# Down projection of the last image from split operands in the buffers of attention

### What does this kernel compute?

```python
h = concat(cls, patches(x) @ W_lin.T + b_lin, txt)          # 32 x 325 tokens x 192
h = h + attention(layernorm(h))                             # 12 heads of 16, causal, with c_proj
n = layernorm(h)
p = sigmoid(n @ router_w + routing_bias)                    # 3 experts, the best 2 kept, weights sum to 1
out = h + ffn_shared(n) + sum_e weight_e(p) * ffn_e(n)
# ffn(n) = (silu(n @ gate) * (n @ up)) @ down, 192 -> 384 -> 192, all in fp32
```

### What was edited?

In the last turn, ScalarE copies h of each unit into a high part of type fp32r (`h_last(k, 0)`), beginning two units behind the tanh, and the down weights in three pieces of four units (behind the tanh of units 1, 3 and 5). GpSimd subtracts the high parts from the fp32 values to get the low parts. All of it goes into the buffers of attention, weights with high and low part side by side. `last_down` then multiplies, for the shared network and the first two experts: in tiles of 128 tokens, high h with both parts of the weights (384 columns) and low h with the high part (192 columns), which leaves two halves of 192 columns in PSUM that VectorE adds one after the other; in the tile of 70 tokens, three products of 192 columns into one accumulator. The last expert's two tiles of 128 tokens stay in fp32. The first product waits for h of ten units, three high and three low parts of h, and all three pieces of the weights.

The diff, without the lines that declare the five new semaphores:

```diff
@@ -97,6 +97,9 @@
 POOL_SPLITS = (1,)
 LOW_BEHIND = {2: (2, 0), 3: (2, 1), 5: (3, 0), 6: (3, 1)}
 FIRST_SCORE_UNIT = 3
+W_LAST_UNITS = UNITS // 3
+LAST_BANK = (6, 4, 2)
+W_LAST_BEHIND = {1: 0, 3: 1, 5: 2}
 EARLY_SCORES, EARLY_BANK = 2, [4, 6]
 EARLY_PAIRS = EARLY_SCORES // 2
 TURNS_AT = [(0, 1), (2,), ()]
...
@@ -356,6 +364,40 @@
             a, c = outer(b + 1)
             bank = ((PROJ_BANK, XT_BANK, YT_BANK, PROJ_BANK) if A else (a, c, PROJ_BANK, a))[e]
             return ps[0:TILE_COLS[t], bank + t // 2, (t % 2) * DIM:(t % 2 + 1) * DIM]
+        def flat(tile, at, n):
+            return shaped(tile[:], [[1, n]], at)
+        def w_last(u, part):
+            return flat((kt, qt, qt_up)[u // W_LAST_UNITS], u % W_LAST_UNITS * 2 * DIM + part * DIM, DIM)
+        def w_last_both(u):
+            return flat((kt, qt, qt_up)[u // W_LAST_UNITS], u % W_LAST_UNITS * 2 * DIM, 2 * DIM)
+        def w_last_piece(j, part):
+            return shaped((kt, qt, qt_up)[j][:], [[2 * DIM, W_LAST_UNITS], [1, DIM]], part * DIM)
+        def h_last(u, part):
+            n = part * UNITS + u
+            for tile, at, count in ((qk_split, 0, 7), (xt, 0, 4), (yt, 0, 4), (wa_hi, 0, 2), (wa_lo, 0, 2), (wb, 0, 2),
+                                    (kt, (PAIRS - 1) * COLS, 1), (qt, (PAIRS - 1) * COLS, 1), (qt_up, (PAIRS - 1) * COLS, 1)):
+                if n < count:
+                    return flat(tile, at + n * COLS, COLS)
+                n -= count
+        def last_accumulator(e, t):
+            c = TILE_COLS[t]
+            if t == TILES - 1:
+                return ps[0:c, e % 2, 0:DIM]
+            if e == FFNS - 1:
+                return ps[0:c, LAST_BANK[0], t * DIM:(t + 1) * DIM]
+            return ps[0:c, LAST_BANK[e] + t, 0:2 * DIM]
         def y_wide(b):
@@ -907,6 +949,31 @@
                     last.then_inc(down_done.sem, 1)
+            def last_down(e, t):
+                b, cols, acc = BATCH - 1, tile_cols(t), last_accumulator(e, t)
+                if t == 0:
+                    pe.wait_ge(h_ready.sem, h_ready.at(b, min(UNITS, UNITS - 2 + e)))
+                    pe.wait_ge(s_h_last_high, CHUNKS * (e + 1))
+                    pe.wait_ge(s_h_last_low, CHUNKS * (e + 1))
+                    pe.wait_ge(s_w_last_low, 3)
+                if e == FFNS - 1 or e == 2 and t == TILES - 1:
+                    pe.wait_ge(summed.sem, summed.at(b, 4 if e == FFNS - 1 and t == TILES - 1 else 2))
+                for c in range(CHUNKS):
+                    u, first, last = CHUNKS * e + c, c == 0, c == CHUNKS - 1
+                    if t == TILES - 1:
+                        mm(acc, h_last(u, 0)[:, cols], w_last(u, 0), first, False)
+                        mm(acc, h_last(u, 0)[:, cols], w_last(u, 1), False, False)
+                        done = mm(acc, h_last(u, 1)[:, cols], w_last(u, 0), False, last)
+                    elif e == FFNS - 1:
+                        done = mm(acc, ht[:, u, cols], w_down_s[:, u, :], first, last)
+                    else:
+                        mm(acc, h_last(u, 0)[:, cols], w_last_both(u), first, False)
+                        done = mm(acc[:, 0:DIM], h_last(u, 1)[:, cols], w_last(u, 0), False, last)
+                if t:
+                    done.then_inc(down_done.sem, 1)
             def turn(i, D, L, A, F):
                 b1, b2, b3 = i + 1, i, i - 1
                 for k in range(UNITS):
@@ -942,9 +1009,10 @@
                     pe.wait_ge(route_seen.sem, route_seen.at(b3, 1))
                     down(0, 2, b3)
                 else:
-                    for t in range(TILES):
-                        down(0, t, b3, A)
-                    pe.wait_ge(h_ready.sem, h_ready.at(b3, UNITS))
+                    for e in range(FFNS):
+                        for t in range(TILES):
+                            last_down(e, t)
+                    return
                 if A:
                     y_to_cols(b2, F)
                 if L:
@@ -1167,6 +1235,17 @@
                 nc.scalar.activation(route[:, 7], route[:, 0], ACT.Exp, scale=-1.0).then_inc(route_exp.sem, 1)
+            def last_h_high(k):
+                act.wait_ge(h_ready.sem, h_ready.at(BATCH - 1, k + 1))
+                copy(h_last(k, 0), ht[:, k, :]).then_inc(s_h_last_high, 1)
+            def last_w_high(j):
+                copy(w_last_piece(j, 0), w_down_s[:, j * W_LAST_UNITS:(j + 1) * W_LAST_UNITS, :]).then_inc(s_w_last_high, 1)
             def turn(i, D, L, A, F):
                 b1, b2, b3 = i + 1, i, i - 1
                 for k in range(UNITS):
@@ -1183,6 +1262,10 @@
                             keep_q(g, b2)
                     if i == 1 and k in SPLIT_BEHIND:
                         ffn_high(SPLIT_BEHIND[k])
+                    if not A and k >= 2:
+                        last_h_high(k - 2)
+                    if not A and k in W_LAST_BEHIND:
+                        last_w_high(W_LAST_BEHIND[k])
                     if not A and k == LONE_ROUTER_UNIT:
                         keep_logits(b3)
                     if not A and k == LONE_ROUTER_UNIT + 2:
@@ -1197,6 +1280,9 @@
                             last = scaled(wide[:, t, DIM:WIDE], h0[:, b1, t, P:DIM], rstd, t)
                         if k == UNITS - 1:
                             last.then_inc(n1_applied.sem, 1)
+                if not A:
+                    for k in range(UNITS - 2, UNITS):
+                        last_h_high(k)
                 if A:
                     for g in range(GROUPS):
                         if g == 2:
@@ -1383,7 +1469,26 @@
                                         ALU.subtract).then_inc(early_low.sem, 1)
+            def last_h_low(k):
+                pool.wait_ge(s_h_last_high, k + 1)
+                nc.gpsimd.tensor_tensor(h_last(k, 1), ht[:, k, :], f32(h_last(k, 0)), ALU.subtract).then_inc(s_h_last_low, 1)
+            def last_w_low(j):
+                pool.wait_ge(s_w_last_high, j + 1)
+                nc.gpsimd.tensor_tensor(w_last_piece(j, 1), w_down_s[:, j * W_LAST_UNITS:(j + 1) * W_LAST_UNITS, :],
+                                        f32(w_last_piece(j, 0)), ALU.subtract).then_inc(s_w_last_low, 1)
             def turn(i, D, L, A, F):
+                if not A:
+                    for k in range(UNITS):
+                        last_h_low(k)
+                        if k in W_LAST_BEHIND:
+                            last_w_low(W_LAST_BEHIND[k])
+                    return
                 if A and i > 1:
                     for part in range(2):
                         start_double_q(part, i)
@@ -1487,6 +1592,31 @@
                         last = v.scalar_tensor_tensor(out=o[0:c, t, :], in0=d, scalar=route[0:c, 6, t, e - 1:e],
                                                       in1=o[0:c, t, :], op0=ALU.mult, op1=ALU.add)
                 last.then_inc(summed.sem, 1)
+            def last_sum(n):
+                b, e = BATCH - 1, n // 2
+                dve.wait_ge(down_done.sem, down_done.at(b, n + 1))
+                if n == 0:
+                    dve.wait_ge(stored.sem, stored.at(b - 1, 32))
+                if n == 2:
+                    dve.wait_ge(pick_chain.sem, pick_chain.at(b, 7))
+                if e:
+                    dve.wait_ge(summed.sem, summed.at(b, n - 1))
+                tiles = ((0, 1), (2,))[n % 2]
+                halves = 2 if n % 2 == 0 and e < FFNS - 1 else 1
+                for half in range(halves):
+                    if half:
+                        dve.wait_ge(s_half_summed, e + 1)
+                    for t in tiles:
+                        c = TILE_COLS[t]
+                        d = last_accumulator(e, t)[:, half * DIM:(half + 1) * DIM]
+                        last = v.scalar_tensor_tensor(out=o[0:c, t, :], in0=d,
+                                                      scalar=route[0:c, 6, t, e - 1:e] if e else 0.5,
+                                                      in1=o[0:c, t, :] if e or half else h1[0:c, t, :],
+                                                      op0=ALU.mult, op1=ALU.add)
+                    last.then_inc(s_half_summed if half < halves - 1 else summed.sem, 1)
             def first_sum(b):
@@ -1695,6 +1825,14 @@
                     last = v.scalar_tensor_tensor(out=route[:, 6], in0=route[:, 5], scalar=0.5, in1=total,
                                                   op0=ALU.mult, op1=ALU.mult)
                 last.then_inc(pick_chain.sem, 1)
+            def add_up(n, b, A):
+                if A:
+                    sum_up(n, b)
+                else:
+                    last_sum(n)
             def turn(i, D, L, A, F):
@@ -1733,8 +1871,8 @@
                     for h in range(2):
                         keep_low(h, xt[:, 2 * h + 1, :], xt[:, 2 * h, :], XT_BANK + h, xt_hi, b1, xt_lo)
                 if F:
-                    sum_up(0, b3, A)
-                    sum_up(1, b3, A)
+                    for n in range(2):
+                        add_up(n, b3, A)
                 if A:
```

(13 more changed lines are left out.)

### What did one profiled run look like?

The page is one execution under the profiler, slowest core; times in us unless marked ns, Lnnn a source line. Parts: engine busy times, 40 slices in busy tenths (PEclk is TensorE's granted clock), DMA queues, the critical chain, the costliest instruction groups (busy, mean ns, idle before and its releaser), DMA issues.

```text
span 239.8 us, 4601 instructions; the slowest of 8 cores (236.2 to 239.8 us)
## 1 busy us (share of the span) xinstructions
PE 227.4 (95%) x1757; PEld 202.1 (84%) x1757; DVE 160.5 (67%) x445; ACT 122.9 (51%) x253; POOL 80.7 (34%) x129
## 2 busy tenths in 40 slices
PE   4799999989999999999999999999999999999994
PEld 1768979869898887999978879999888798999994
DVE  6047999948659864799855548898555466566752
ACT  2034969766738874543857844547666313232200
POOL 7020207013947740263395511633755102000000
PEclk9999999999999999999999999999999999999999
DMA  6999604101550000000340000002400000100001
GB/s 135 292 317 308 238 1 127 44 3 33 137 198 0 0 3 1 3 0 0 92 120 0 4 0 4 0 0 88 123 0 3 3 0 0 46 0 0 3 0 42
DMA packets 7029, 14.18 MB, mean 59 GB/s; under 512 B 1484, under 2 KB 4832, under 8 KB 6880
## 3 DMA queue, kind: packets, MB, share of 16 engines
q1 hardware_dynamic: 5984, 11.89, 15.8%
q0 software_dynamic: 1024, 2.00, 3.5%
HBM read 8.89 MB, written 1.00 MB: 41 GB/s over the span
## 4 chain that ended last, share of the span: by engine, by line
PE 78%; DVE 7%; ACT 6%; DMA 4%; issue 2%; POOL 1%; POOLq 0%; DVEq 0%; ACTq 0%
PE ps L528 73%; PE ps L532 4%; DMA once<-in_first 3%; DMA qt_up<-qt_up 2%; ACT probs L1120 1%; ACT wide L1100 1%; DVE qk_split L1584 1%; PE ps L852 1%; ACT qt_up L1091 1%; ACT qt L1091 1%; DVE stats L1504 1%; POOL rstd L1352 1%; DVE rotated L1578 1%; ACT once L1108 1%; ACT wf L1091 1%
## 5 line engine op out<-in xcount | busy, mean ns | idle before, releaser
L528 PE MATMUL ps<-xt,wf 128*128 128x326 f32 (+1 forms) x480 | 81.6, 326 | 1.1 <-ACT qt_up L1091 0.7
L528 PEld LDWEIGHTS ps<-xt,wf 128*128 128x128 f32 (+1 forms) x480 | 68.8, 188 | 7.7 <-issue 4.2
L528 PE MATMUL ps<-w_down_s,ht 128*128 128x192 f32 (+1 forms) x288 | 49.6, 328 | 0.0
L528 PEld LDWEIGHTS ps<-w_down_s,ht 128*128 128x128 f32 (+1 forms) x288 | 44.3, 174 | 1.8
L1461 DVE SCALAR_TENSOR_TENSOR once<-once,ps 128x326 f32<-128x326 f32 x48 | 23.6, 492 | 30.9 <-ACT once L1108 30.8
L1120 ACT ACTIVATE probs<-ps 128x792 f32<-128x792 f32 (+1 forms) x48 | 31.4, 668 | 15.3 <-PE ps L528 14.9
L1108 ACT ACTIVATE once<-ps 128x326 f32<-128x326 f32 x48 | 21.2, 442 | 26.2 <-PE ps L528 26.0
L1468 DVE TENSOR_TENSOR ht<-once,ps 128x326 f32<-128x326 f32 x48 | 23.8, 495 | 1.6
L1344 POOL TENSOR_TENSOR probs<-probs,const 128x512 f32<-128x512 f32 x17 | 20.2, 1190 | 11.2 <-ACT probs L1120 11.1
L1100 ACT ACTIVATE wide<-h,rstd 128x192 f32<-128x192 f32 (+1 forms) x30 | 14.4, 520 | 11.2 <-POOL rstd L1356 11.2
L528 PE MATMUL ps<-qt,kt 128*128 128x198 f32 (+4 forms) x72 | 16.9, 272 | 1.3 <-ACT probs L1120 0.8
(11 more groups left out here) (137 smaller groups left out, 380.7 us busy)
## 6 DMA issues: line engine op xcount, KB each, us to landing
ht<-in_w_ffn SPq DMA_DIRECT2D x2, 768.0 KB, 10.2
raw_apart<-in_w_ffn SPq DMA_DIRECT2D x2, 768.0 KB, 14.1
kt<-kt SPq DMA_DIRECT2D x16, 81.5 KB, 2.6
probs<-in_x_cols SPq DMA_DIRECT2D x2, 591.0 KB, 9.4
once<-in_first SPq DMA_DIRECT2D x2, 583.5 KB, 7.2
w_down_s<-in_w_down SPq DMA_DIRECT2D x1, 1152.0 KB, 7.2
probs<-in_w_rows SPq DMA_DIRECT2D x1, 772.0 KB, 8.1
out<-o SPq DMA_DIRECT2D x4, 192.0 KB
```

Of the source, the lines that this page charges most:

```text
L528: return nc.tensor.matmul(dst, lhs, rhs, start=first, stop=last)
```

### What were the times without the change?

| what | before |
|---|---|
| median of 3 runs, us | 242.05 (240.31 to 242.65) |
| profiled execution, us | 241.88 |
| its span, slowest core, us | 239.8 (cores: 236.2 to 239.8) |
| granted TensorE clock, mean of the span | 0.999 to 1.0 on all cores |
| busy: PE, DVE, ACT, POOL, us | 227.4, 160.5, 122.9, 80.7 |
| products of `ht` with `w_down_s`, all images | 288 records, 49.6 us |
| chain of waits, share of PE | 78% |

### What was expected?

The prediction took TensorE to bound the kernel where the change acts. Cheaper split products end it 1.4 us earlier, less 0.2 us for the splitting, giving 240.8 us, range 239.7 to 242.3.

### What happened to the run time?

The kernel now needs 0.52% less time.

| | before | after |
|---|---|---|
| median, us | 242.09 | 240.29 |
| ratio of the times | 1 | 0.9948 (95%: 0.9924 to 0.9972) |
| profiled execution: its time, us | 241.88 | 239.64 |
| span of its slowest core, us | 239.8 | 237.7 |
| busy: PE, DVE, ACT, POOL, us | 227.4, 160.5, 122.9, 80.7 | 225.9, 163.3, 129.3, 95.7 |

The kernel is 0.5% faster: 0.0052 x 242.09 = 1.26 us, by the interval 0.7 to 1.8 us. The medians of this table take in all 20 runs of each kernel, of which 7 before and 4 after met a slower state of the chip; the ratio, and every other time and ratio in this document, is of the rest, whose medians are 241.4 and 240.1 us. The last line of the table is read in the timeline of a core, from the start of the first matmul of the last down projection to the end of the last addition into `o`. It shortened by 1.39 us.

A forecast was written before the change was run, and what follows sets the result against it.

The forecast's parts named there:

- The sum of TensorE's products: Last down projection: first three experts 2.5 us each instead of 2.93, last expert saves 0.16 us; TensorE ends 1.4 us earlier.
- The 384-column form: Split product of 384 columns in the last down projection, estimated at 0.175 us by column from feed-forward products of 326 columns.
- The splitting hides: GpSimd's subtractions before the last down projection take 10.5 us, to about 224 us, 1 us before the first product.
- 0.2 us off the gain: Allowance at the first down product, which waits for all three thirds of the weights, despite 1 us of slack.
- the feared slowing beside VectorE: GpSimd's subtractions before the last down projection run a third slower beside VectorE; the first product waits about 3 us.
- 12 more additions: Extra VectorE work expected in the last down projection, said to still fit under TensorE's 2.5 us an expert.
- the price of an expert: VectorE's additions in the last down projection: 4 x 0.37 + 0.41 = 1.9 us an expert, under 2.5 us.
- the slower side: Whole kernel slower by over 1%, chance 0.11; strongest way: slower GpSimd subtractions, about 3 us of waiting, 243.6 us.
- the strongest way to end slower: GpSimd a third slower beside VectorE, first down product waits about 3 us, time 243.6 us; slower by over 1%: 0.11.

### Why was the prediction right, and where it was off?

**The main cause of the gain.** TensorE bounds the last down projection, and the split products take less of its time than the fp32 ones: the stretch from the first product to the end of the last addition went from 12.31 to 10.92 us on every core, 1.39 us, beside a measured gain of 1.26 us (ratio 0.9948, 0.9924 to 0.9972). With the high and low parts made but every product left in fp32, the stretch was 12.31 us again and the ratio 1.0015 (0.9984 to 1.0045). The 80 gate and up products just ahead of the stretch took 12.22 us in both kernels. So the order of the code and the work of ScalarE and GpSimd neither bring the gain nor cost time that the trace shows; the products bring it.

**The sum of TensorE's products** held term by term. A pair of 384 and 192 columns was put at 0.285 us and measured 0.285 (four pairs in 1.14 us); three narrow products with 70 tokens were put at 0.27 us and measured 0.27; fp32 products stayed at 0.326. The prediction said that TensorE ends 1.4 us earlier and the kernel takes 240.8 us, 1.25 us less; the stretch lost 1.39 us and the kernel 1.26. That these two figures agree to 0.01 us is partly luck, with an interval of 0.7 to 1.8 us. Its two halves were measured apart: with the tiles of 70 tokens back in fp32 the stretch was 11.56 us, so the wide tiles bring 0.75 us and the small ones 0.64 us.

**The 384-column form carries the wide tiles.** The prediction took its price, an estimated 0.175 us, from a 326-column product by scaling. With three narrow products in place of the pair of 384 and 192 columns, which all sum into one accumulator and spare VectorE six additions, a tile of 128 tokens took 0.335 us for each unit against 0.326 in fp32, and the kernel fell back to a ratio of 0.9998 (0.9972 to 1.0023).

**The splitting hides**, as forecast, with more room than forecast. The prediction put the last low part of the weights 1 us ahead of the first product and took 0.2 us off the gain for it. It was ready 1.6 us ahead, on the slowest core at 222.25 us against 223.85. GpSimd's chain for it (five units of h, three thirds of the weights) took 9.7 us where 10.5 were taken, mostly because a third of the weights took 1.84 us and not 2.0; a unit took 0.9 us as was taken, with VectorE busy beside it, so the feared slowing beside VectorE did not come. In the stretch the 0.2 us that were taken off were not needed; whether they were in the whole time, its interval of 0.7 to 1.8 us can't tell.

**VectorE fits only narrowly.** The prediction miscounted here: it gave VectorE 12 more additions, and there are six (445 instructions became 451). It did no harm, since the price of an expert, four wide additions and a narrow one in 1.9 us, used the right count. The prediction said that this fits under TensorE's 2.5 us. By rate that was right (ten additions in 3.59 us, 0.36 each, where 0.37 was taken), but VectorE starts late: it first has the routing steps to do, and works without a gap from 229.82 to 233.41 us, with 0.16 us of waiting before the last three additions. Two of these end at 234.31 us, and the last one starts at 234.37 us, behind TensorE's last product: TensorE still sets the end, by 0.06 us. With the last expert's tiles split as well, VectorE could have set it; that was not tried.

**The price of the slower side was too low.** As the strongest way to end slower the prediction let GpSimd run a third slower, the first product wait about 3 us, and the time grow by as much. The wait itself was a little too long by its own numbers (10.5 us become 14.0, which ends 2.5 us late), and the condition did not come true. But the price of such a wait was tried: with GpSimd's low parts of the weights made twice, the first product waited 4.1 us and the kernel took 247.5 us, by the ratios 7.7 us more than the changed kernel. During the wait TensorE's granted clock fell, and read 0.50 in the four microseconds behind it. With 26 unread products in the wait the clock stayed at 1.00 and the kernel took 245.2 us. So the late operand cost the wait and then a slow stretch: on the slowest core 13.40 - 10.92 = 2.5 us on top of the 4.1, on the others 1.6 to 2.9. With the wait filled, the stretch was 10.98 to 11.01 us. What a wait of 3 us or less does to the clock was not tried. The Trainium skill says of the mechanism, in "TensorE: Matmul & The Clock Gate", section "What's actually happening": "the default state is throttled, and activity releases the throttle." The trace agrees, with 0.50 of full speed, the 1.2 GHz level.

### What carries over to other kernels?

Where TensorE is full and its products are fp32, count the split form by rows of the same shape: with 128 stationary columns and 192 moving ones, three narrow products cost what one fp32 product does (0.335 against 0.326 us), and only joining the two that share the stationary operand (0.285 us), or a smaller stationary tile (0.27 us with 70 columns), gained. If the preparation can hide on idle engines, check which operand TensorE waits for first and how early it is ready; where that can come late, price the wait with the slow clock behind it (4.1 us of waiting cost about 7 us), or keep TensorE busy through it. For a change of half a per cent, a stretch of the trace that repeated to 0.01 us over the eight cores, wherever the clock stayed up and nothing was waited for, separates causes that the interval of whole-kernel times, 0.3% wide to either side, does not.

### What did the runs show of the hardware?

**Small VectorE instructions wait for a GpSimd instruction.** In the kernel before, with GpSimd idle, the routing steps on 128x3 elements took 0.16 us each:

```profile
226.83 0.16 DVE L1679 TENSOR_TENSOR route<-route 128x3 f32<-128x3 f32 x1
...
227.06 0.16 DVE L1682 TENSOR_TENSOR route<-route 128x3 f32<-128x3 f32 x1
```

In the changed kernel the same steps of core 3 meet GpSimd's subtractions:

```profile
225.66 0.77 POOL L1475 TENSOR_TENSOR qt<-ht,xt 128x326 fp32r<-128x326 f32 x1
...
226.02 0.43 DVE L1809 TENSOR_TENSOR route<-route 128x3 f32<-128x3 f32 x1
...
226.37 0.15 DVE L1810 TENSOR_TENSOR route<-route 128x3 f32<-128x3 f32 x1
...
226.38 0.76 POOL L1475 TENSOR_TENSOR qt_up<-ht,yt 128x326 fp32r<-128x326 f32 x1
226.44 0.73 DVE L1811 TENSOR_TENSOR route<-route 128x3 f32<-128x3 f32 x1
```

The two that overlap a running subtraction take 0.43 and 0.73 us, and end just behind it (226.45 against 226.43, 227.17 against 227.14), while the one between them takes 0.15. The same two lengths appear on core 0 and in the run with the products in fp32. With the low parts of the weights made twice, one step that started behind a subtraction of 1.80 us took 1.58 us and ended 0.02 us after it (229.00 against 228.98 us). The gate's multiplications on VectorE, with one input in PSUM, keep their 0.49 us beside GpSimd. The Trainium skill, "SBUF — State Buffer", section "SBUF: two separate sides", describes this: the port pair that VectorE and GpSimd share is an exclusive lock for a whole instruction, which a VectorE instruction with two SBUF inputs also needs when GpSimd's instruction reads SBUF. The trace agrees. From the first of the routing steps that follow the last unit to the first addition VectorE took 2.03 us instead of 1.09 before. It did not move the end, since the last addition still followed TensorE's last product, but it used up nearly all of VectorE's room.

**The cost of a narrow product depends on its stationary columns.** With 192 moving columns, split products start 0.11 us apart with 128 stationary columns (four triples in 1.34 us) and 0.09 us with 70 (three products in 0.27 us); fp32 products take 0.326 us with either. The Trainium skill, "TensorE: Matmul & The Clock Gate", section "LDWEIGHTS (loading the stationary operand)", gives the load as columns divided by 1.2 in ns: an estimate of 107 ns for 128, more than 192 columns take to stream at 2.4 GHz, and 58 ns for 70. By that estimate the weight load sets the pace of the first form, and the measured 0.11 us agrees; no run tested that cause by itself.
